# Unused products on TensorE in the last four steps of self-attention

### What does this kernel compute?

```python
scores = jnp.einsum('sbhd,tbhd->bhst', q, k) * scale
attn = jax.nn.softmax(scores, axis=-1)
ctx = jnp.einsum('bhst,tbhd->sbhd', attn, v).reshape(s_len, bsz, d)
attn_out = ctx @ out_w.T + out_b
x = _ln(src + attn_out, ln1_g, ln1_b)
tok = x.reshape(-1, d)
logits = tok @ gate_w.T + gate_b
topv, topi = jax.lax.top_k(jax.nn.softmax(logits, axis=-1), 2)
...
for e in range(8):
    h = jax.nn.relu(tok @ w1[e].T + b1[e]) @ w2[e].T + b2[e]
    moe_out = moe_out + combine[:, e:e + 1] * h
return _ln(x + moe_out, ln2_g, ln2_b)
```

### What does the change do?

In each of the last four steps (`u` from 32 to 35), behind the step's other products, TensorE makes 4, 0, 2 and 16 products of the identity with `ctx_t`, 512 columns of f32 each, into `ps_s` banks 2 and 3 in turn. They wait for no semaphore and raise none; nothing reads what they write. `ctx_t` was last written for chunk 15, ahead of the projection in step 32.

```diff
+            def idle_products(u):
+                for n in range((4, 0, 2, 16)[u - UNITS]):
+                    nc.tensor.matmul(ps_s[:, 2 + n % 2, :], ident[:, :], ctx_t[:, :], start=True, stop=True)
+
             def ranks(c):
...
                 if odd and 1 <= k <= NC:
                     tokens(k - 1)
+                if u >= UNITS:
+                    idle_products(u)
```

### What does the profiler show before the change?

One profiled execution on the slowest core, in us unless ns is written; L12 is line 12 of the kernel. 1 busy time (PEld: TensorE's weight loads), 2 busy tenths in 40 slices (PEclk: granted clock), 3 DMA queues, 4 the chain that ended last, 5 costly groups with the idle time before them and its releaser, 6 DMA issues.

```text
span 618.9 us, 16103 instructions
## 1 busy us (share of the span) xinstructions
PE 460.4 (74%) x6397; PEld 369.0 (60%) x6397; DVE 286.8 (46%) x1072; ACT 279.0 (45%) x509; POOL 262.2 (42%) x266
## 2 busy tenths in 40 slices
PE   2769885999976688888988872069999999996000
PEld 2647663666653466676766652059999999995000
DVE  5855464674442424545456446104333433444572
ACT  2234455476677545555464520024544554452242
POOL 2432552464400100145334556405565566568473
PEclk9878888899979879789899975569999999999555
DMA  7830068011111100122122211843667776760462
GB/s 208 268 85 1 20 249 279 19 35 37 36 34 68 54 3 3 38 72 60 33 59 68 73 55 52 277 168 117 194 209 214 211 233 202 222 212 7 170 170 68
DMA packets 59918, 70.89 MB, mean 115 GB/s; under 512 B 9181, under 2 KB 40616, under 8 KB 59844
## 3 DMA queue, kind: packets, MB, share of 16 engines
q1 hardware_dynamic: 53364, 60.90, 32.2%
q0 software_dynamic: 4992, 8.54, 4.2%
q10 hardware_dynamic: 1488, 0.43, 0.3%
HBM read 44.18 MB, written 25.91 MB: 113 GB/s over the span
## 4 chain that ended last, share of the span: by engine, by line
PE 46%; ACT 5%; DVE 4%; issue 4%; DMA 2%; SPq 2%; POOL 2%; POOLq 0%; ACTq 0%
PE bank L1857 13%; PE bank L1693 5%; PE bank_s L1715 3%; PE bank_s L1676 3%; PE bank L1733 2%; PE bank_s L1846 2%; PE bank L1756 2%; PE bank_s L1848 2%; PE bank L1846 2%; PE bank_s L1847 2%; PE bank L1847 2%; PE bank L1848 2%; PE bank_s L1834 2%; PE bank L1740 2%; ACT k_bd L1196 1%
## 5 line engine op out<-in xcount | busy, mean ns | idle before, releaser
L1636 POOL DMA_INDIRECT expert_rows<-ex,k_bd x92 | 93.9, 1020 | 84.9 <-DVE ex L1542 62.7
L1857 PE MATMUL bank<-k_bd,k_all 128*128 128x128 f32 x736 | 85.9, 275 | 0.0
L1857 PEld LDWEIGHTS bank<-k_bd,k_all 128*128 128x128 f32 x736 | 84.1, 192 | 0.1
L1613 POOL DMA_INDIRECT sorted_rows<-x_row,dest x64 | 62.4, 976 | 38.2 <-issue 25.1
L1286 ACT ACTIVATE k_all<-bank_s,k_bd 128x512 f32<-128x512 f32 x46 | 31.6, 688 | 80.9 <-PE bank_s L1848 80.8
L1527 DVE TENSOR_TENSOR x_lo<-bank_s,x_hi 128x512 fp32r<-128x512 f32 x23 | 15.9, 691 | 68.0 <-ACT x_hi L1278 68.0
L1693 PE MATMUL bank<-wv_m,src_all 128*32 128x128 f32 x1024 | 39.2, 291 | 10.7 <-ACT v_bd L1203 6.9
L1601 POOL TENSOR_TENSOR rstd<-var,neg_half 128x4 f32<-128x4 f32 x8 | 8.3, 1033 | 80.9 <-DVE var L1388 80.9
L1203 ACT ACTIVATE v_bd<-bank 128x512 f32<-128x512 f32 x32 | 18.9, 590 | 51.8 <-PE bank L1693 51.7
L1693 PEld LDWEIGHTS bank<-wv_m,src_all 128*32 128x32 f32 x1024 | 29.1, 116 | 18.3 <-ACT v_bd L1203 10.5
L1353 DVE TENSOR_REDUCE neg_max<-bank_s 128x16 f32<-128x512 f32 x32 | 20.6, 685 | 40.9 <-PE bank_s L1676 40.9
(11 more groups left out here) (223 smaller groups left out, 1098.6 us busy)
## 6 DMA issues: line engine op xcount, KB each, us to landing
wr<-wtab_r SPq DMA_DIRECT2D x23, 512.0 KB, 4.8
k_bd<-wtab_f SPq DMA_DIRECT2D x23, 322.0 KB, 5.3
k_bd<-sorted_rows SPq DMA_DIRECT2D x23, 264.0 KB, 2.9
residuals<-x SPq DMA_DIRECT2D x8, 512.0 KB, 2.9
q_all<-expert_rows SPq DMA_DIRECT2D x8, 512.0 KB, 4.8
sorted_rows<-fill SPq DMA_DIRECT2D x9, 264.0 KB, 2.5
x_t<-in_x SPq DMA_DIRECT2D x8, 256.0 KB, 6.6
c_t<-in_ctx SPq DMA_DIRECT2D x8, 256.0 KB, 4.3
```

The lines of the kernel that those rows point to most:

```text
L1613: nc.gpsimd.indirect_dma_start(xs[:, :], bass.IndirectOffsetOnAxis(dest[:, c, k, q:q + 1], 0), x_row[:, k, c * NQ + q, :], None).then_inc( ...
L1636: nc.gpsimd.indirect_dma_start(y_all[:, :], bass.IndirectOffsetOnAxis(xt[:, j % XB, q, D:D + 1].bitcast(U32), 0), y_sb[:, j % 2, q, :], No ...
L1857: mm = nc.tensor.matmul(bank[:, q * D:(q + 1) * D], hid[:, j % 2, f, q * P:(q + 1) * P], wf[:, j % WB, f * P:(f + 1) * P], start=(f == 0 a ...
```

### How long did it take before?

| what | before |
|---|---|
| median of 3 runs | 623.41 us (620.24 to 625.24) |
| profiled execution, its own time | 620.76 us |
| its span in the trace | 618.9 us |
| PE busy | 460.4 us (74%), 6397 matmul records |
| PEld busy | 369.0 us (60%) |
| DVE / ACT / POOL busy | 286.8 / 279.0 / 262.2 us |
| mean granted TensorE clock | 0.865 |
| largest share of the chain that ended last | PE L1857 (second expert layer), 13% |

### Faster or slower?

Run time went up by 0.77%.

With the change the kernel took 627.77 us (median of 20 runs, 621.72 to 632.79) against 623.14 us before (20 runs, 617.75 to 632.39). The ratio is 1.0077, 95% interval 1.0048 to 1.0106: 3.0 to 6.6 us slower. The ratio leaves out runs that lie well above the fastest of their kernel, six of the 20 before and one of the 20 after; the plain means of all 20 are 627.23 and 624.55 us, 2.7 us apart.

A forecast was written before the change was run, and what follows sets the result against it. It took TensorE as idle before the experts, held by serial routing, scatters and loads, then as the bounding chain to the end of the expert stage. Terms +2.7 + 0.5 - 0.7 = +2.5 us gave 626.0 us, range 621.5 to 630.0.

The forecast's parts named there:

- The size of the delay: Before the ranks of chunk 14: four added products take some 5 us, so ranks, y_hat and all that follows come 2.7 us late.
- the two products of step 34: In the last routing: the two added products hide in a wait or add up to 1 us, entered as +0.5 us.
- a faster clock in the last routing: Token transposes and gate products run faster and may give 1 us back, entered as -0.7 us.
- its three terms: The parts of the predicted sum: +2.7 us delay, +0.5 us for two products, -0.7 us for faster transposes and gate products.
- The sixteen: Ahead of the experts: they end between 400 and 404, experts start at 409, the clock falls again; at the lower level, cost 8 us.
- The strongest way to the other side: Clock still up when the experts start: products shrink by 2.5 us, transposes by 0.5; time 623 or 621.5 us; no separate chance given.

### Why was the prediction right?

The prediction was 626.0 us (621.5 to 630.0), slower by 2.5 us; measured were 627.77 us and a ratio of 1.0077 (1.0048 to 1.0106).

**The main cause is the four products in front of the ranks of chunk 14.** The ranks give the tokens their places in the sorted list, which VectorE writes to `place`. TensorE ran its products in program order: these ranks were ready to go and now came 5.35 us later, VectorE waited 3.41 us for them, and the last tokens' normalisation, gate, ranks, scatters and loads moved with it. Counted in each trace from the last transposes ahead of the added products, the experts started 2.49 us later than before with these four products alone, and 2.59 with the whole change; the time of the kernel with the four alone, 1.001 (0.9951 to 1.0068), can neither confirm nor refute that. With sixteen in their place they started 12.55 us later and the kernel took 1.0208 of its time. With the same four behind the ranks, and the other eighteen products left in, they started 1.27 us earlier than before, at 0.9965 of the time (0.9914 to 1.0017).

**The size of the delay: a little too small.** The prediction put 5 us of products between projection and ranks and 2.7 us on `place`. The products measured 5.35 us, and `place` came 3.5 us later (10.01 us behind those last transposes instead of 6.50). The term took the ranks as done 4.8 us behind the projection, where products, ranks and the read of them took 5.5.

**The two products and the faster clock.** The prediction added 0.5 us for the two products of step 34 and took off 0.7 for a faster clock in the last routing. The two cost nothing that shows: the ranks of chunk 15 start 18.94 us behind the same transposes with them and 18.97 with the four alone. The clock did give back about 1 us: the token transposes took 0.66 us instead of 1.12, the gate products 1.17 instead of 1.87. So the last ranks were 3.5 - 1.0 = 2.5 us late, the sum that was predicted, with each of its three terms off, by 0.8, 0.5 and 0.3 us. That these errors cancel is luck.

**What did not come into the sum: the way from there to the experts.** The experts' rows wait for two things, the scatters behind `place` of chunk 14 and, behind the last ranks, SyncE's padding and weight loads. Before, SyncE was the last of the two. After, the scatters were: they start 3.5 us later, no product that the clock made faster stands ahead of them, and SyncE, done with the weights at 408.6, waited 1.5 us for them. So the row loads were issued 3.8 us later than before, counted from the same transposes (37.84 against 34.03). They then took 4.32 us instead of 5.54, which leaves 2.6. The rows' loads took 4.3 us in the two traces with 2.6 to 2.7 us between the issues of the last weight load and the first row load, and 5.3 to 6.0 in the five others in which TensorE stood waiting for the rows, with 1.3 to 1.5 us between; that weight loads still under way slow them is an inference from this. So the cause, the four products, was as predicted, but the 1 us from the clock reached the experts by way of shorter loads, which the prediction did not have; that the total fits to a tenth of a microsecond is luck too.

**The sixteen: no cost and no gain, for the reason given.** The prediction let them end 5 to 9 us ahead of the experts, and the clock fall in between. They ended 9.08 us ahead, the clock fell 2.3 us behind their end, and the first tile again began at the lower level. With the sixteen alone the experts started 40.06 us behind the transposes counted from, against 39.61 before. The strongest way to the other side, a clock still up at the experts' start, was priced at 2.5 us of products and 0.5 of transposes; with 25 products that reached up to the rows it saved 2.83 us in the first tile of the one trace.

On the clock gate the Trainium skill ("TensorE: Matmul & The Clock Gate", Part 1) says that the default state is throttled and that activity releases the throttle. The traces agree: the sixteen alone began at a granted clock of 0.50 and ended at 1.00, without any reader of their results, and 25 of them carried the upper level into the first tile.

**What stays open.** From those last transposes ahead of the change to the end the two traces differ by 2.95 us (255.16 against 252.21), of which 0.36 arise behind the experts' start, where the seven traces that begin the experts at the lower clock scatter by 2.4 us (210.6 to 213.0). The plain means differ by 2.7 us, and the interval of the ratio begins at 3.0 us. Its middle, 4.8 us, is more than the traces show, and that is not explained. The other 6.35 us of the two spans lie ahead of the first added product, where both kernels issue the same work, and are taken for scatter. Only one execution of the changed kernel was traced.

### What carries over to other kernels?

Work that only keeps TensorE's clock up was free here only in a wait of TensorE itself: look at what stands behind it in the engine's order, and put it behind the last product that another engine waits for, not in front. Four products in front of such a product cost 2.5 us, sixteen 12.5, and the same four behind it nothing. It paid only if the clock lasted up to the work that was to profit. In single traces, 16 products ended 7 to 9 us early and gave nothing in the first expert tile, 22 ended 2.5 us early and gave nothing there, and 25 met the rows and saved 2.8 us; over twelve runs the 22 took 0.9921 of the time, for which no trace gives the reason. Where single executions scatter by 1%, read a change of half a per cent from starts in the trace, counted from the last point that the change cannot move, and ask of each gain whether it lies on the path that ends last: 1 us won ahead of the last ranks did not bring the rows' loads forward, because the scatters held them.

### What did the runs show of the hardware that was not expected?

The same program text takes different times before the change is reached: the context transposes of chunk 15 started between 359.01 and 373.06 us in eight traces. Much of it is the granted clock. From the first products with `wv_m`, in block B, to those transposes it took 158.5 us at a mean of 0.93 in the run with 22 products in the last step, and 171.3 us at 0.83 in the run with the four behind the ranks. TensorE was busy for 133.9 and 147.9 us of that with the same products (3,499 and 3,500 records), and over all eight traces the stretch is longer the lower its clock. The Trainium skill ("TensorE: Matmul & The Clock Gate", Part 1) says that the point at which the clock rises differs from run to run of one kernel. The traces agree in that the same work met a different clock in each, here with 12.8 us between the two ends.

The time for which the clock outlasted a run of products also differed: 2.3 us behind the sixteen of the change, 2.8 behind the 22 (the first transposes had begun by then), 5.3 behind the sixteen alone, and 4.3 behind the last expert before.
